# A graph attention kernel: TensorE waits for the masks of two steps at a time

### Which function is being tuned?

```python
energy = leaky_relu(s_src[:, :, None] + s_dst[:, None, :], negative_slope=0.2)
energy = where(adj[None] > 0, energy, NEG_INF)
attention = softmax(energy, axis=-1)
h_prime = einsum('hij,hjd->hid', attention, h)
```

### What was edited?

In `turn`, TensorE's wait for `masks_ready`, and the `sem_inc` behind it, stand before every second step only, and the wait asks for the masks of that step and of the next. Releases (`masks_free`, `plane_done`) stay as they were, and so do the other engines.

```diff
                     for s in range(CHUNK * c, CHUNK * c + CHUNK):
-                        pe.wait_ge(masks_ready, i * TURN + (s + 1))
-                        pe.sem_inc(waited, 1)
+                        if s % 2 == 0:
+
+                            pe.wait_ge(masks_ready, i * TURN + (s + 2))
+                            pe.sem_inc(waited, 1)
                         for k in PLANE_ORDER:
```

### What does the profiler show before the change?

How to read it: one execution, slowest core, us unless ns; L and a number is a source line. 1 busy time by engine, 2 the same in 40 slices (tenths; PEclk the granted TensorE clock), 3 DMA queues, 4 the chain that set the end, 5 groups by cost and what they waited for, 6 DMA issues and landing times. The chain is left out here.

```text
span 2739.5 us, 114837 instructions
## 1 busy us (share of the span) xinstructions
PE 2579.2 (94%) x49857; PEld 2042.8 (75%) x49857; DVE 2138.8 (78%) x7547; ACT 1537.8 (56%) x1622; POOL 153.9 (6%) x267
## 2 busy tenths in 40 slices
PE   4559999999999999999999999699999999999999
PEld 4559999999999999999999989444444444444444
DVE  5768989989899899899899899786555556555554
ACT  3469989999899899899899899120000000000000
POOL 1101101001101111011100000000000000000000
PEclk9779999999999999999999999799999999999999
DMA  7967656666666666576566312200000000000000
GB/s 114 156 139 125 101 96 101 99 116 93 103 110 99 101 111 95 89 124 95 90 118 101 64 40 70 90 1 1 1 0 0 0 0 1 32 0 31 0 31 15
DMA packets 79297, 188.61 MB, mean 69 GB/s; under 512 B 8544, under 2 KB 17760, under 8 KB 79200
## 3 DMA queue, kind: packets, MB, share of 16 engines
q0 software_dynamic: 36864, 67.13, 25.8%
q1 hardware_dynamic: 42336, 120.41, 13.4%
HBM read 371.66 MB, written 17.17 MB: 142 GB/s over the span
## 5 line engine op out<-in xcount | busy, mean ns | idle before, releaser
L575 ACT ACTIVATE MK<-SN,TB 128x1024 fp8e5<-128x1024 f32 x1328 | 1388.2, 1146 | 23.4 <-DMA SN<-srow 23.4
L510 PE MATMUL acc<-XR,MK 128*128 128x66 f16 x32768 | 1045.0, 195 | 16.9 <-DVE MK L642 13.5
L510 PEld LDWEIGHTS acc<-XR,MK 128*128 128x128 fp8e5 x32768 | 1031.2, 98 | 20.1 <-issue 20.1
L824 PE MATMUL sum<-ED,HS 128*128 128x512 fp8e5 x4096 | 893.5, 380 | 0.7 <-issue 0.4
L824 PEld LDWEIGHTS sum<-ED,HS 128*128 128x128 f16 x4096 | 401.4, 98 | 481.7 <-issue 8.2
L967 DVE TENSOR_SCALAR ED<-PK 128x128 uint16 (+1 forms) x4096 | 461.7, 186 | 376.2 <-PE sum L824 376.2
L636 DVE TENSOR_TENSOR MK<-MK,AU 128x2048 uint16<-128x2048 uint16 x512 | 623.5, 1218 | 41.0 <-ACT MK L575 37.0
L621 DVE TENSOR_SCALAR MK<-SN,NT 128x1024 fp8e5<-128x1024 f32 x720 | 519.6, 746 | 12.0 <-DMA SN<-srow 12.0
L510 PE MATMUL acc<-XR,AU 128*128 128x99 f16 x8192 | 401.3, 211 | 20.8 <-DMA XR<-xs 16.4
L510 PEld LDWEIGHTS acc<-XR,AU 128*128 128x128 fp8e5 x8192 | 385.5, 99 | 26.6 <-issue 19.4
L115 POOL DMA_DIRECT2D CA<-in_adj x256 | 152.6, 599 | 1328.2 <-PE PKP L130 1321.4
(11 more groups left out here) (117 smaller groups left out, 644.1 us busy)
## 6 DMA issues: line engine op xcount, KB each, us to landing
XR<-xs SPq DMA_DIRECT2D x128, 528.0 KB, 3.6
CA<-in_adj POOLq DMA_DIRECT2D x256, 256.0 KB, 10.1
SN<-srow SPq DMA_DIRECT2D x8, 2048.0 KB, 14.3
xs<-X SPq DMA_DIRECT2D x4, 2112.0 KB, 13.1
PK<-in_x SPq DMA_DIRECT2D x8, 512.0 KB, 11.6
XG<-in_x SPq DMA_DIRECT2D x8, 512.0 KB, 5.5
x<-XG SPq DMA_DIRECT2D x8, 512.0 KB, 6.0
H1T<-x SPq DMA_DIRECT2D x8, 512.0 KB, 7.7
```

The lines of the kernel that those rows point to most:

```text
L510: return pe.matmul(acc[:, bank, col:col + rhs.free_size()], lhs, rhs, start=False, stop=False, skip_group_check=True)
L575: c = act.activation(MK[:, n % MASKS, h, :], SN[:, g % 2, h, :], ACT.Relu, bias=TB[:, n, h:h + 1], scale=BIG, saturate=False)
L824: mm = pe.matmul(acc[m][:], HS[:, n, part, :], edges, start=(n == 0 and part == 0), stop=(n == NB - 1 and part == 1))
```

### How long did it take before?

| | us |
|---|---|
| time, median of 3 runs | 2740.91 (2739.66 to 2743.07) |
| time of the profiled execution | 2741.34 |
| its span | 2739.5 |
| TensorE matmul, busy | 2579.2 (94%) |
| VectorE, busy | 2138.8 (78%) |
| ScalarE, busy | 1537.8 (56%) |

### Faster or slower?

Change in run time: +0.6%.

The changed kernel takes 2758.59 us (median; 2756.81 to 2759.86) against 2741.55 us before: 17.0 us more, a ratio of 1.006 with a 95% interval of 1.0048 to 1.0072.

A forecast was written before the change was run, and what follows sets the result against it. TensorE was taken to bound the attention stage. Removed waits were next to nothing; eight groups losing 2.0 us each made 16, cut to 13 us for groups with masks in store: 2754 us, range 2744 to 2763.

The forecast's parts named there:

- TensorE bounds the stage but for waits after each group's start: Attention stage: TensorE runs without gaps except 26 mask waits, 13.5 us in all, about two us per row group.
- the removed waits are worth 0 to 3 us: TensorE's stream: 256 fulfilled waits taken out at step borders were priced at 0 to 3 us.
- a group can lose one step at most while the masks keep their times: Each row group: a pair waiting for its second masks ends at most one step, 2.0 us, later.
- the discount: Across the eight row groups: some have masks in store and lose less, so 13 us was taken instead of 16.
- The sum without the discount: Attention stage: eight row groups each lose one step of 2.0 us, making 16 us.
- The way to the other side: Most groups: the odd step's masks already lie there at the even step; time stays 2741 us; within 0.2% given 17%.

### Why was the prediction right, and what it undersized?

Forecast were 13 us more, 2754 us (2744 to 2763); 17.0 us more came, 2758.59.

**The main cause.** Where TensorE has caught up with the engines that make the masks, the pair can't start before its second mask exists; the wait ends at the same moment as the second step's own wait did (84.03 us after the group's start before, 84.05 after, in the fourth group), but two steps of work then remain in place of one. TensorE has no gap from there to the end of the group, so each group ends one step (64 matmuls, 2.0 us) later: 196.94 us became 198.99 in the fourth, and the six middle groups each grew by 2.03 to 2.11 us. Over the eight groups that is the main part of the 17.0 us by which the kernel got slower. Shown by runs: with the waits and increments of all steps put back, but each asking for the pair, the kernel took 2759.34 us against 2758.59 of the change and 2742.29 of the kernel before; with pairs in the first four of every eight steps alone, where the last waits of these groups stand, 2760.1.

**That TensorE bounds the stage but for waits after each group's start: right.** Its wait for masks grew from 13.5 to 30.1 us in the whole run, 16.6 us, and the attention by 17.2 in the same two traces. The Trainium skill, "Perfetto Trace Analysis", Optimization Strategy, says to look for the gaps of the engine that is being optimized and to find the instruction that will update the semaphore it waits for; the trace agrees, for these gaps, which end with the xor on VectorE that makes the last part of the masks, grew by 16.6 us. The sum shows where the cost lies and is not its price: with pairs in the first four of every eight steps alone it was 28.3 us, and the kernel no faster. Nor is it spread as the prediction read it, at about two us per group: before, 8.0 of the 13.5 us lay in the last group, and 0.3 to 1.4 in each of the six ahead of it. This did no harm, since what a group loses hangs on its last wait and not on the sum.

**That the removed waits are worth 0 to 3 us: right, at its lower end.** It rested on one, two and four steps taking 2.15, 4.14 and 8.11 us, which leaves no room for a border. Putting 256 waits and increments back, with the pair's condition, moved the time by 0.75 us (2759.34 against 2758.59), within the scatter.

**That a group can lose one step at most while the masks keep their times: right, with its condition.** For pairs the masks did keep their times, 83.47 and 83.48 us after the start of the group for the one that decided. With one wait for four steps, where the sum in the same way is three steps for each of eight groups, 48 us, they did not: the loss was 112 us.

**The term that was mis-sized: the discount for groups that "will have masks in store and lose less", 13 us in place of 16.** Nothing measured stood behind it, and no group lost less than 1.9 us. The groups are alike where it counts: the last wait ended 84.03 to 84.04 us after the start in each of the second to fifth groups of the kernel before, so what held in the one group shown held in these. The sum without the discount, 16 us, was the better one. So 3 of the 4 us that the forecast fell short are this discount. What the sum lacked beside it, 1 us, stands mostly in the first group, which lost 2.9 us: 2.0 in its first four steps, where TensorE now waits for two pairs, and 0.9 in the next four, mostly in idle time for which the profile names no cause. This 0.9 us is not explained.

**The way to the other side, that the second step's masks mostly lie there when TensorE comes to the first, and the time stays: not so.** It was read from runs of four steps without a wait. The same misreading spoiled a later expectation, for pairs in the last four of every eight steps alone. No step there had waited, so I expected 2743.5 us; it took 2751.59, and the trace shows waits of 1.28 and 0.77 us for the second mask of a pair. A step without a wait has its own mask, and says nothing of the next one's.

### What carries over to other kernels?

A wait for two pieces of work in place of one was paid here where the second piece was not yet made when the consumer came to the first, also where single pieces had not waited, by up to one piece for each stretch that then ran without a gap; where the second piece lay ready it was free. To size it, find the last wait of each stretch that then runs without a gap, and ask when the later item is made, not whether the step waits today. If the consumer also feeds the producer, as the packing does here, check that the loop has room: for pairs it had (the masks came at the same moments), for fours it had not (24.96 us from turn to turn in place of 24.09).

### What did the runs show of the hardware?

In the kernel before, some groups begin partly at the lower of TensorE's two clock levels (1.2 of 2.4 GHz) and some not, and it costs nothing. Windows of TensorE behind two clearings (busy, granted clock, DMA share, GB/s), each after a wait of about 1.4 us for the copies, and the edge matmuls in them:

```profile
364.00:369.00 5.00, 4.42 (x64) 0.66 0.40 116
...
758.00:762.00 4.00, 3.52 (x81) 1.00 0.45 137
```

```profile
364.90 4.63 PE L510 MATMUL acc<-XR,AU 128*128 128x99 f16 x64 [0.25 <-issue]
...
758.80 3.09 PE L510 MATMUL acc<-XR,AU 128*128 128x99 f16 x64 [0.25 <-issue]
```

The 0.66 is a mean over both levels. In the group that begins at 364 us the 64 edge matmuls took 4.63 us, at 758 us 3.09. Yet both groups last the same, 196.95 us (561.28 - 364.33) and 196.94: TensorE waits for the masks later on in both, the last of these waits ends 84.03 us after the start of either, and the slower start is taken out of the waits ahead of it.
